# Adapter weights read back by sample, and the set-up work of VectorE, ScalarE and GpSimd put in another order

## What was changed

Sample 0's part of `wdb` is read back by DMAs of its own, with a semaphore of its own, and VectorE scales `wdb` sample by sample instead of all at once. The last chunk's bank is copied before the first sample's down weights are split, not after. The split of the up weights moves: its ScalarE part to between the second and third store of deltas, its VectorE part to chunks 11 to 14 of the delta loop. The three passes over the condition's rows move from these chunks to the body of sample 1. The split of sample 1's down weights goes ahead of the first body on VectorE, and ahead of the second half of `h` on GpSimd; the rounding of the down weights goes one step earlier. The tiles of the `early` stack are put in another order, and GpSimd has waits for those that now live longer.

```diff
@@ -105,11 +105,11 @@
         with ExitStack() as early:
             k.stage = sb("stage", [P, 4, 2048], F32, early)
             k.delta = sb("delta", [P, 8, 512], F32, early)
+            k.ones = sb("ones", [P, P], F32, early)
+            k.junk = sb("abs_junk", [P, 512], BF16, early)
+            k.row = sb("row", [P, NR - 1, D], F32, early)
             k.cw = sb("cw", [H, NW, D], F32, early)
             k.base = sb("base", [P, 4, D], F32, early)
-            k.junk = sb("abs_junk", [P, 512], BF16, early)
-            k.ones = sb("ones", [P, P], F32, early)
-            k.row = sb("row", [P, NR - 1, D], F32, early)
         k.wt_hi = sb("wt_hi", [P, NG, PC], F32R)
         k.wt_lo = sb("wt_lo", [P, NG, PC], F32R)
         k.act_t = [sb(f"act_t_{n}", [P, DC, L], F32R) for n in ("hi", "lo")]
@@ -201,7 +201,8 @@
     chunk_in = [s(f"chunk_in{i}") for i in range(SLOTS)]
     delta_ready, delta_evac = s("delta_ready"), s("delta_evac")
     delta_out = [s(f"delta_out{i}") for i in range(4)]
-    wd_raw_in, wu_raw_in = s("wd_raw_in"), [s("wu_raw_in_0"), s("wu_raw_in_1")]
+    wd_raw_in = [s("wd_raw_in_0"), s("wd_raw_in_1")]
+    wu_raw_in = [s("wu_raw_in_0"), s("wu_raw_in_1")]
     chain, cvec_mm, rows_mm = s("dve_chain"), s("cvec_mm"), s("rows_mm")
     lin_ready, tanh_ready, ones_ready = s("lin_ready"), s("tanh_ready"), s("ones_ready")
     abs_ready, total_mm, dn_ready = s("abs_ready"), s("total_mm"), s("dn_ready")
@@ -641,10 +642,12 @@
             def load_wd():
                 act.wait_ge(delta_out[0], 4 * DMA)
                 act.wait_ge(delta_out[1], 4 * DMA)
-                for n in range(DC):
-                    act.dma_start(k.wdb[:, :, n * BN:(n + 1) * BN],
-                                  scratch[0, n].rearrange("b k j (q n) -> (k j q) b n", n=BN))\
-                       .then_inc(wd_raw_in, DMA)
+                for i, own in enumerate((slice(0, 1), slice(1, NB))):
+                    for n in range(DC):
+                        act.dma_start(k.wdb[:, own, n * BN:(n + 1) * BN],
+                                      scratch[0, n, own].rearrange("b k j (q n) -> (k j q) b n",
+                                                                   n=BN))\
+                           .then_inc(wd_raw_in[i], DMA)
 
             def load_wu():
                 act.wait_ge(delta_out[2], 4 * DMA)
@@ -665,14 +668,14 @@
                         act.activation(k.b2[:, b, :], k.b2[:, b, :], ACT.Tanh)\
                            .then_inc(tanh_ready, 1)
                     load_wd()
-            act.wait_ge(ones_ready, 2)
-            act.activation(squares[:, 0:1], k.mhalf[:, 0:1], ACT.Gelu)
+                    act.wait_ge(ones_ready, 2)
+                    act.activation(gelu[:, 0, 0:1], k.mhalf[:, 0:1], ACT.Gelu)
+                    for n in range(2 * DC):
+                        act.wait_ge(up_in[n], DMA)
+                        act.activation(up_part(k.up_hi, n), k.xres[:, 2 + n, :], ACT.Copy)\
+                           .then_inc(up_hi_ready, 1)
             relu_of(0)
             load_wu()
-            for n in range(2 * DC):
-                act.wait_ge(up_in[n], DMA)
-                act.activation(up_part(k.up_hi, n), k.xres[:, 2 + n, :], ACT.Copy)\
-                   .then_inc(up_hi_ready, 1)
             scaled(0, 0)
             mean_squares(0)
             act.wait_ge(delta_ready, 2 * NC)
@@ -693,14 +696,12 @@
                 dve.wait_ge(xt_in, (b + 1) * DMA)
                 wait(dve, l0_down, b)
                 dve.tensor_copy(xt_hi[:, :, :], k.xt[:, :, :]).then_inc(xh_ready, 1)
-                if b == 0:
-                    dve.wait_ge(wd_raw_in, 2 * DMA)
-                    dve.scalar_tensor_tensor(
-                        k.wdb[:, :, :], k.wdb[:, :, :], 0.1,
-                        base[:, 0, :].unsqueeze(1).to_broadcast([P, NB, D]), ALU.mult, ALU.add)\
-                       .then_inc(wdb_ready, 1)
-                dve.wait_ge(wdb_ready, 1)
-                dve.tensor_copy(wd[0][:, :], k.wdb[:, b, :]).then_inc(wh_ready, 1)
+                dve.wait_ge(wd_raw_in[min(b, 1)], 2 * DMA)
+                own = k.wdb[:, b, :]
+                dve.scalar_tensor_tensor(own, own, 0.1, base[:, 0, :], ALU.mult, ALU.add)\
+                   .then_inc(wdb_ready, 1)
+                dve.wait_ge(wdb_ready, b + 1)
+                dve.tensor_copy(wd[0][:, :], own).then_inc(wh_ready, 1)
 
             def split_up(b):
                 dve.wait_ge(wu_raw_in[min(b, 1)], 2 * DMA)
@@ -791,12 +792,9 @@
                     if u == 0:
                         split_h(b, 1)
                         if first:
-                            split_down(1)
                             split_up(1)
                     if u == 1 and not last:
                         split_relu(b + 1)
-                    if first and 2 <= u < 5:
-                        round_down(u - 2)
                     if u == 5 and not last:
                         split_h(b + 1, 0)
                     if u == 6 and last:
@@ -809,6 +807,8 @@
                         normalise_first()
                     if u == 3 and not last:
                         add_adapter(b + 1)
+                    if first and 1 <= u < 4:
+                        round_down(u - 1)
                     if u == 4 and last:
                         split_h(NB, 0)
                     if u == 5:
@@ -821,6 +821,8 @@
                             split_up(b + 2)
                     if u == 7:
                         add_mlp(b, 1)
+                    if b == 1 and u in (1, 3, 5):
+                        condition_rows(u // 2)
 
             def rest_up(n):
                 dve.wait_ge(up_hi_ready, n + 1)
@@ -902,17 +904,14 @@
                     condition_row(2 * (c - 3) + 1)
                 if c == 8:
                     base_weights()
-                if 11 <= c < 14:
-                    condition_rows(c - 11)
-                if c == 14:
-                    dve.wait_ge(b2_ready, 3)
-                    split_down(0)
+                if 11 <= c < 11 + 2 * DC:
+                    rest_up(c - 11)
+            split_down(0)
             split_relu(0)
             split_up(0)
-            for n in range(2 * DC):
-                rest_up(n)
             add_adapter(0)
             split_h(0, 0)
+            split_down(1)
             for b in range(NB):
                 body(b)
             rest_qk(0)
@@ -978,6 +977,10 @@
 
             def rest_weights(b):
                 pool.wait_ge(wt_hi_ready, b + 1)
+                if b >= 4:
+                    pool.wait_ge(b2_ready, 3)
+                if b == LAST:
+                    pool.wait_ge(wdb_ready, NB)
                 lo(half_piece(k.wt_lo, b), xt_flat, half_piece(k.wt_hi, b), wt_lo_ready)
 
             def norm_scale(b):
@@ -993,15 +996,17 @@
                 w2 = k.w2[:, :].unsqueeze(1).to_broadcast([P, TT, D])
                 b2 = k.b2[:, b, :].unsqueeze(1).to_broadcast([P, TT, D])
                 pool.wait_ge(xc_ready, b * 4 + 4)
+                pool.wait_ge(b2_ready, 3)
                 pool.tensor_tensor(part, part, w2, ALU.mult).then_inc(xw_ready, 1)
                 pool.wait_ge(xw_ready, b + 1)
                 pool.tensor_tensor(part, part, b2, ALU.add).then_inc(x3_ready, 1)
 
             def body(b):
                 first, last = b == 0, b == LAST
+                if first:
+                    split_down(1)
                 split_h(b, 1)
                 if first:
-                    split_down(1)
                     split_up(1)
                 if not last:
                     split_relu(b + 1)
```

## What the kernel has to compute

```python
def _L0_cond_ref(x, h_lang, Wd, bd, Wu, bu, Wdd, bdd, Wdu, bdu):      # adapter
    dWd = ((h_lang @ Wdd.T + bdd) * DELTA_SCALE).reshape(B, BN, D)    # 0.1, one per sample
    dWu = ((h_lang @ Wdu.T + bdu) * DELTA_SCALE).reshape(B, D, BN)
    Wd_b = Wd + dWd
    Wu_b = Wu + dWu
    down = jax.nn.relu(jnp.einsum('bld,bnd->bln', x, Wd_b) + bd)
    up = jnp.einsum('bln,bdn->bld', down, Wu_b) + bu
    return x + up

def _L1_cond_ref(x, cond, norm_w, up_w, down_w):                      # MLP
    scale = cond @ norm_w.T + 1.0
    ms = jnp.mean(x * x, axis=-1, keepdims=True)
    h = x * (scale[:, None, :] * jax.lax.rsqrt(ms + EPS))
    u = h @ up_w.T
    val, gate = jnp.split(u, 2, axis=-1)
    h = val * jax.nn.gelu(gate, approximate=False)
    hq = h + jax.lax.stop_gradient(act_quant(h) - h)
    wq = down_w + jax.lax.stop_gradient(weight_quant(down_w) - down_w)
    return hq @ wq.T + x

def _L2_cond_ref(input, convInfo, weight, bias, lin_w, lin_b):        # conditioned norm
    mean = jnp.mean(input, axis=-1, keepdims=True)
    var = jnp.mean(jnp.square(input - mean), axis=-1, keepdims=True)
    out = (input - mean) * jax.lax.rsqrt(var + EPS) * weight + bias
    tar_bias = jnp.tanh(convInfo @ lin_w.T + lin_b)[:, None, :]
    return (out + tar_bias) * weight + bias

# _L3_cond_ref: a transformer block (attention and a gated MLP), not touched by the change
```

## Where the time went without the edit

| | before |
|---|---|
| median of 3 runs | 1191.36 us (1189.87 to 1191.98) |
| profiled execution | 1189.2 us, span 1187.4 us |
| mean granted TensorE clock | 0.949 |
| TensorE busy | 1089.0 us (92%) |
| VectorE busy | 719.0 us (61%) |
| ScalarE busy | 638.5 us (54%) |
| GpSimd busy | 364.0 us (31%) |

### One profiled run, no edit

The page is one execution under the profiler, slowest core; times in us unless marked ns, Lnnn a source line. Parts: engine busy times, 40 slices in busy tenths (PEclk is TensorE's granted clock), DMA queues, the critical chain, the costliest instruction groups (busy, mean ns, idle before and its releaser), DMA issues.

```text
span 1187.4 us, 18646 instructions
## 1 busy us (share of the span) xinstructions
PE 1089.0 (92%) x6950; PEld 736.2 (62%) x6950; DVE 719.0 (61%) x1076; ACT 638.5 (54%) x994; POOL 364.0 (31%) x299
## 2 busy tenths in 40 slices
PE   5648899999994798999999999999999999999978
PEld 2116688888873242566666666666666656646768
DVE  1364666666675767666666675666665666665242
ACT  0124677777773356655555564664665565555431
POOL 0014345666551000322321421331241232223233
PEclk9758999999997599999999999999999999999989
DMA  9971111111103232122131131132122122200000
GB/s 333 412 199 36 54 55 54 54 36 38 36 1 125 63 111 68 72 55 59 50 90 37 36 126 37 37 104 58 28 86 69 44 81 55 62 12 2 9 10 18
DMA packets 48937, 86.37 MB, mean 73 GB/s; under 512 B 9040, under 2 KB 21200, under 8 KB 46608
## 3 DMA queue, kind: packets, MB, share of 16 engines
q1 hardware_dynamic: 44400, 80.99, 20.8%
q10 hardware_dynamic: 4448, 4.20, 1.4%
HBM read 61.82 MB, written 23.07 MB: 71 GB/s over the span
## 4 chain that ended last, share of the span: by engine, by line
PE 60%; DVE 3%; ACT 2%; issue 2%; POOL 1%; SPq 0%; DMA 0%; POOLq 0%; ACTq 0%; DVEq 0%
PE bank L75 12%; PE bank L1332 11%; PE bank L76 10%; PE bank L77 10%; PE score_pair L1320 9%; PE score_pair L1301 5%; DVE maxes L1654 1%; PE bank L1340 1%; PE bank L1258 1%; ACT probs L1523 1%; PE bank L1369 1%; PE bank L1349 1%; DVE act_t_lo L1685 1%; PE bank L1309 1%; ACT act_t_hi L1541 0%
## 5 line engine op out<-in xcount | busy, mean ns | idle before, releaser
L1654 DVE TENSOR_REDUCE maxes<-score_pair 128x2 f32<-128x1024 f32 x256 | 312.8, 1225 | 218.3 <-PE score_pair L1301 217.3
L1523 ACT ACTIVATE probs<-score_pair 128x1024 f32<-128x1024 f32 x256 | 261.9, 1023 | 222.4 <-PE score_pair L1320 222.2
L1806 POOL TENSOR_TENSOR hid_lo<-full_c,hid_hi 128x512 fp32r<-128x512 f32 x64 | 83.2, 1301 | 267.2 <-ACT hid_hi L1553 267.2
L75 PE MATMUL bank<-act_t_hi,wt_hi 128*128 128x256 f32 (+1 forms) x520 | 160.8, 309 | 1.3 <-DVE act_t_hi L1631 1.3
L76 PE MATMUL bank<-act_t_lo,wt_hi 128*128 128x256 f32 (+1 forms) x520 | 149.0, 287 | 0.0
L77 PE MATMUL bank<-act_t_hi,wt_lo 128*128 128x256 f32 (+1 forms) x520 | 148.7, 286 | 0.0
L1320 PE MATMUL score_pair<-stack_q,stack_k 49*128 49x512 f32 x512 | 129.9, 504 | 13.6 <-ACT probs L1523 11.4
L1332 PE MATMUL bank<-probs,v 128*32 128x512 f32 x1024 | 139.9, 619 | 0.1
L75 PEld LDWEIGHTS bank<-act_t_hi,wt_hi 128*128 128x128 f32 x520 | 100.0, 192 | 60.1 <-issue 57.2
L1301 PE MATMUL score_pair<-stack_k,stack_q 48*128 48x512 f32 x512 | 111.7, 432 | 8.0 <-DVE maxes L1654 4.0
L75 PE MATMUL score_pair<-up_hi,h_hi 128*128 128x512 f32 x256 | 106.8, 417 | 2.2 <-POOL h_lo L939 2.2
(11 more groups left out here) (176 smaller groups left out, 1984.7 us busy)
## 6 DMA issues: line engine op xcount, KB each, us to landing
qk_scratch<-split SPq DMA_DIRECT2D x28, 512.0 KB, 2.7
stack_q<-qk_scratch SPq DMA_DIRECT2D x192, 64.0 KB, 2.1
stack_k<-qk_scratch SPq DMA_DIRECT2D x192, 64.0 KB, 2.1
stage<-wdd_t SPq DMA_DIRECT2D x8, 1024.0 KB, 9.1
stage<-wdu_t SPq DMA_DIRECT2D x8, 1024.0 KB, 11.4
xt<-x_t SPq DMA_DIRECT2D x8, 512.0 KB, 3.7
xres<-x SPq DMA_DIRECT2D x8, 512.0 KB, 4.7
xt<-pieces SPq DMA_DIRECT2D x8, 512.0 KB, 3.3
```

The source lines that it names most:

```text
L75: pe.matmul(out, left[0], right[0], start=start, stop=False)
L1523: act.activation(probs[:, t % 2, 2 * jj:2 * jj + 2, :], ST[:, :, :], ACT.Exp, scale=DH ** -0.5).then_inc(exp_ready, 1)
L1654: dve.tensor_reduce(out[:, :, 4 * jj + t], banks[i % len(banks)][:, :, :], axis=AX.X, op=ALU.max).then_inc(max_ready, 1)
L1806: pool.tensor_tensor(out, value, hi, ALU.subtract)\
```

## A guess before measuring

TensorE, nearly always busy from the first sample's MLP on, was taken to set the end. The terms 4.7 + 3.4 + 1.5 + 1.5 - 1 = 10.1 us saved gave 1181.3 us, range 1176.5 to 1187.0.

## Timing with the edit

Faster: a run takes 1.5% less time than it did.

| | before | after |
|---|---|---|
| median | 1190.61 us (1189.14 to 1191.98, 4 runs) | 1172.23 us (1170.97 to 1176.02, 4 runs) |
| profiled execution | 1189.2 us, span 1187.4 us | 1170.97 us, span 1169.2 us |
| mean granted TensorE clock | 0.949 | 0.958 |
| TensorE busy | 1089.0 us | 1078.8 us |
| VectorE busy | 719.0 us | 722.4 us |

The ratio after to before is 0.9851, 95% interval 0.9825 to 0.9877: 18.4 us less, where 10.1 us less was forecast. TensorE does the same 6950 matmuls in 10.2 us less busy time.

The account below looks back on a forecast made before the run.

Parts of the forecast that it names:

- The three passes over the condition's rows: Sample 1's body: three condition-row passes of 2.28 us each, mostly in VectorE's waits, lose 1 us.
- The earlier start: First sample's MLP: last bank emptied earlier, one sample scaled, rest-of-up passes between deltas; first transposes start about 4.7 us earlier.
- The wait for sample 1's weights: First body: TensorE's 3.4 us wait for sample 1's adapter weights goes, as their split moves ahead of the body.
- The clock: Behind the wait for sample 1's adapter weights, where the clock is low again (stretch mean 0.86): 1.5 us given back.
- the earlier rounding of the down weights: Rounding of the down weights done earlier: may return another 1.5 us.
- Its way to a slower kernel: MLP pipeline: passes take twice 6.8 us beside GpSimd, all holding up TensorE; 13.7 us lost against 11.1 won, 1194.0 us; chance 0.04.

## Afterwards

### Why the prediction was right in direction and too small in size

**The main cause.** The change takes 18.4 us off (1190.61 to 1172.23 us). Most of it lies in the MLP of the first sample: from its first matmul to VectorE's first product of sample 1 it took 46.41 us before and 35.20 us after, 11.2 us less. Of these, 5.8 us are waits of TensorE that went (7.0 to 1.2 us idle), and 5.4 us are the same matmuls at a higher clock (39.41 to 34.03 us busy, mean granted clock 0.87 to 1.00). A second trace of both kernels gives 9.6 us for the stretch, 5.3 us of waits and 4.3 us of clock. The earlier start of this MLP adds about 5 us (92.25 to 87.15 us).

**The earlier start: right in size, partly by luck.** The prediction gave 4.7 us for emptying the last delta bank first, scaling one sample, and doing the rest of the up weights between the deltas. From the start of the last chunk to the first MLP matmul it was 25.89 us before and 21.51 after: 4.4 us. The chunk itself came 0.7 us earlier, by the landing of a DMA. The transposes that the 4.7 us were meant for came 5.9 us earlier (88.77 to 82.89 us), more than forecast, and 0.8 us of it was lost again ahead of the MLP. About half of that loss is a cost of the change itself: beside the split moved ahead of the body, GpSimd's low part of `h` took 1.64 us instead of 1.26, and with that split put back it took 1.26 us again. With only the rest-of-up passes put back where they were, the way from the last chunk to the MLP was 2.1 us longer; with only `wdb` read back whole, the first down projection came 1.5 us later.

**The wait for sample 1's weights: right.** The prediction took its 3.4 us as gone, because the split of the down weights moves ahead of the body. It is gone, and with only that split put back, on VectorE and on GpSimd, it returned as 3.5 us and the kernel took 1178.84 us instead of 1172.23. What ended this wait is read best from the timeline: the view names VectorE's last step for the up weights (`wu_hi`), but in the program the matmul waits only for the down weights and the input. GpSimd's low part of the down weights ended at 103.58 us, and the matmul started 0.26 us later, at 103.84; the same 0.26 us stands in the second trace of the kernel before and in the run with the split put back.

**The clock: the step that failed.** The prediction gave back 1.5 us for a low clock and looked for it only behind that one wait. The trace has 5.4 us. A row of the trace of before said so: a mean clock of 0.86 in the 33 us from 92 to 125 us is (1 - 0.86) x 33 = 4.6 us of full-speed time, and 0.96 in the next 32 us another 1.3 us. By the starts of the matmuls, the 1.5 us were right for the place that they were meant for: the nine matmuls from 103.84 us took 3.7 us, and the same nine took 2.2 us in the changed kernel; with the split put back the loss behind the wait was 1.5 us again. Two other places were left out. At the MLP's start the first eleven matmuls were 0.43 us apart instead of 0.23, and the first 24 took 7.9 us instead of 5.7: 2.2 us. Behind the two later waits it was another 1.6 us. In the second trace of both kernels the three places have 1.5 us, 2.7 us and nothing.

That the clock counts without any wait going is shown by extra matmuls in three of the gaps of the kernel before: they left the MLP's start at 92.29 us, ran its first matmuls at 0.23 us, made the first body 1.7 to 3.3 us shorter than in the two traces of that kernel, and the kernel 0.03 to 0.42% faster. What decides the clock at the MLP's start stays open. The gap ahead of it is 2.2 us in both kernels. An earlier gap, 2.1 us ahead of the transposes, went with the change, but it is gone with `wdb` read back whole too, and there the clock was low from the start. It was full in both traces of the changed kernel, low from the start also with the rest-of-up passes put back, and with the split put back it fell 1.5 us after the start. Open as well is why it fell behind the two later waits in one trace of the kernel before (1.8 and 1.8 us) and not in the other (1.5 and 1.8 us).

The two levels of these paces fit 1.2 and 2.4 GHz, half and full clock; the Trainium skill, "TensorE: Matmul & The Clock Gate", section "What's actually happening", names the same two levels, and the trace agrees: 0.427 us a matmul with a granted clock of 0.50, 0.232 us with 1.00.

**The other waits in the first body: right in kind, too small.** For the earlier rounding of the down weights the prediction gave 1.5 us. The wait for these weights fell only from 1.8 to 1.2 us. But another, 1.8 us for the addition of sample 1's adapter, went altogether. Together 2.4 us. The second goes back to the rounding too, as far as the runs tell: before, a rounding pass of 2.24 us at 117.45 us stood in VectorE's program ahead of this addition at 121.12 us; after, it comes earlier. The split that moved ahead of the body is not the reason, as the wait stayed away with that split put back. No run moved the rounding alone.

**The three passes over the condition's rows: right in kind.** The prediction lost 1 us on them. Sample 1's body is 1.3 us longer (31.53 to 32.79 us between first products), and at the MLP's end 0.4 us of that is left. Its way to a slower kernel, passes doubled beside GpSimd's work, came true for one of the three: it took 4.42 us instead of 2.28. But it fell into time in which VectorE had waited for ScalarE, and TensorE stayed full (32.47 of 32.79 us).

**A gain with no term: the tail.** From the MLP's last product to the end the first pair of traces has 2.3 us less, 834.2 to 831.9 us. In the same traces the clock rises 23 us after the transformer's first score matmul instead of 30; in a second trace of both kernels it was 24 and 29 us, and the tail 1.6 us shorter. The instructions there are the same. That the rise is the whole of it is not shown: two variants of the changed kernel have the late rise (28.1 and 28.7 us) and from the first score matmul to the end hardly take longer, 803.9 and 804.3 us against 803.2 and 804.2 in the changed kernel and 805.9 and 805.0 before. Why the rise moves stays open too; all this is 1 to 3 us of the result.

Sum of the first pair of traces: 0.7 + 4.4 + 5.8 + 5.4 - 0.4 + 2.3 = 18.2 us, the difference of the spans; the second pair differs by 15.3 us. Of the 8.1 us that the forecast of 10.1 us lacks to 18.2, 3.9 us are the clock and 0.9 us the waits, 3.0 us are the chunk's landing and the tail, which had no term, and the passes cost 0.6 us less than taken; the start gave 0.3 us less.

### What to carry to other kernels

Where TensorE's granted clock is below 1.00 in a stretch, take (1 - clock) x length as the clock's own term in the sum (here 5.9 us, of which 5.4 us came back), and look for every place in the stretch at which the clock is low, not only behind the longest wait. A wait removed gave back its length and what the matmuls behind it lost: here 3.4 us and 1.5 us. The rest of the term lay at two other places, where nearly the same gaps came with a low clock in one trace and with the full one in another, so that part is the uncertain one.

Where a step stands in the program of an engine that works in order counts as much as how long it takes: putting the split of one sample's weights back into the body cost about 7 us at no change of work. Passes moved into another engine's full phase cost little here, 0.4 us for three of them, as they fell into VectorE's own waits, even where contention doubled one.

### What the runs showed of the hardware

Some VectorE passes that fall beside a GpSimd one do not run slower, they wait for its end. The timelines of VectorE and of GpSimd in the changed kernel:

```profile
128.13 4.42 DVE L891 TENSOR_TENSOR b<-b,row 128x2048 f32<-128x2048 f32 x1
...
138.14 2.28 DVE L891 TENSOR_TENSOR b<-b,row 128x2048 f32<-128x2048 f32 x1
```

```profile
128.03 2.37 POOL L956 TENSOR_TENSOR xres<-xres,bu 128x1024 f32<-128x1024 f32 x1
```

GpSimd began 0.10 us earlier and ended at 130.40 us; from there the pass took 2.15 us to its end at 132.55, about its own 2.28. The same is seen on a cast of 0.29 us, which took 2.31 us at 69.30 us beside GpSimd's 2.45 us from 69.01. The Trainium skill, "SBUF — State Buffer", section "Who interferes with whom", describes a pair of ports that VectorE and GpSimd share as an exclusive lock; the trace agrees: 4.42 us instead of 2.28. Not every pass waits: in the kernel before, a product of VectorE at 109.85 us, which reads its bank of PSUM, lay within GpSimd's 2.40 us from 109.15 and took its usual 0.75 us. In the kernel before, this chain stood ahead of sample 1's down projection: a scaling of 0.42 us took 2.56 us, and a cast of 0.29 us took 1.38 us, while GpSimd made the low parts one after another (1.67, 2.38 and 0.90 us), and TensorE waited 3.4 us.
